# Paired stores, other banks for lower pixels and convolution, and a shared tap column in every strip

**Trace summary.** One profiled execution on the slowest core, in us unless ns is written; L12 is line 12 of the kernel. 1 busy time (PEld: TensorE's weight loads), 2 busy tenths in 40 slices (PEclk: granted clock), 3 DMA queues, 4 the chain that ended last, 5 costly groups with the idle time before them and its releaser, 6 DMA issues.

```text
span 930.8 us, 18524 instructions; the slowest of 8 cores (927.4 to 930.8 us)
## 1 busy us (share of the span) xinstructions
PE 894.1 (96%) x6831; PEld 529.9 (57%) x6831; DVE 822.7 (88%) x760; ACT 700.2 (75%) x1027; POOL 718.4 (77%) x376
## 2 busy tenths in 40 slices
PE   1989999999999999999999999999999999999997
PEld 0346655655655655655566566656666666666641
DVE  0664999999998999999999999999998989898997
ACT  4746788788778788878778777887778777777761
POOL 0001588889888889889889988998889888888875
PEclk9999999999999999999999999999999999999998
DMA  9918678777878877767888998877788888888764
GB/s 196 218 27 186 131 165 187 173 173 157 177 166 186 179 164 174 170 149 179 189 201 193 202 201 196 190 171 183 173 198 189 199 191 203 192 194 200 179 153 105
DMA packets 130397, 164.29 MB, mean 177 GB/s; under 512 B 18740, under 2 KB 101252, under 8 KB 130308
## 3 DMA queue, kind: packets, MB, share of 16 engines
q1 hardware_dynamic: 130020, 162.99, 78.8%
q10 hardware_dynamic: 288, 0.13, 0.0%
HBM read 25.96 MB, written 16.78 MB: 46 GB/s over the span
## 4 chain that ended last, share of the span: by engine, by line
PE 84%; DVE 5%; SPq 4%; DMA 3%; ACT 2%; issue 2%; POOL 1%; DVEq 0%; ACTq 0%; POOLq 0%
PE fresh L857 26%; PE sums L872 21%; PE mixed_h L844 13%; PE side L904 6%; PE side L829 6%; PE side L811 3%; DVE sums L1080 3%; PE side L823 3%; PE side L803 3%; DMA band<-plane 2%; PE sums L803 1%; SPq L392 1%; PE sums L811 1%; SPq L362 1%; SPq L360 1%
## 5 line engine op out<-in xcount | busy, mean ns | idle before, releaser
L1080 DVE SCALAR_TENSOR_TENSOR sums<-plane,w_dw_sb,sums 128x1024 f32<-128x1024 f32 (+1 forms) x506 | 594.1, 1210 | 51.6 <-ACT sums L641 44.8
L463 POOL TENSOR_TENSOR filtered<-copied_h,gains 128x1024 f32<-128x1024 f32 x121 | 287.1, 2373 | 34.7 <-ACT copied_h L603 31.0
L857 PEld LDWEIGHTS fresh<-sq,filtered 128*128 128x128 f32 x2032 | 245.8, 191 | 96.6 <-ACT plane L614 49.9
L857 PE MATMUL fresh<-sq,filtered 128*128 128x128 f32 x2032 | 292.3, 287 | 1.0 <-ACT plane L614 1.0
L872 PE MATMUL sums<-band,diagonals 96*32 96x512 f32 (+2 forms) x2064 | 228.3, 582 | 2.6 <-DMA band<-plane 2.2
L614 ACT COPY plane<-fresh 128x512 f32<-128x512 f32 x254 | 149.5, 589 | 43.6 <-PE fresh L857 39.2
L479 POOL TENSOR_TENSOR gate<-second,gate 128x1024 f32<-128x1024 f32 x63 | 149.1, 2367 | 9.3 <-ACT gate L661 0.8
L483 POOL TENSOR_TENSOR X<-projected,X 128x512 f32<-128x512 f32 x62 | 79.7, 1286 | 97.0 <-ACT projected L673 97.0
L470 POOL TENSOR_TENSOR second<-product,second 128x1024 f32<-128x1024 f32 x63 | 150.5, 2390 | 2.9 <-DVE second L1080 2.9
L844 PE MATMUL mixed_h<-w_in_sb,spectra 64*128 64x256 f32 x1024 | 145.2, 402 | 2.0 <-ACT spectra L597 1.1
L603 ACT COPY copied_h<-mixed_h 128x1024 f32<-128x1024 f32 x121 | 121.5, 1004 | 31.8 <-PE mixed_h L844 31.7
(11 more groups left out here) (100 smaller groups left out, 711.2 us busy)
## 6 DMA issues: line engine op xcount, KB each, us to landing
band<-plane SPq DMA_DIRECT2D x756, 130.0 KB, 2.5
band<-plane SPq DMA_DIRECT2D x136, 129.8 KB, 2.4
X<-in_x SPq DMA_DIRECT2D x64, 256.0 KB, 5.4
result<-X SPq DMA_DIRECT2D x126, 128.0 KB, 2.5
stat_x<-in_x SPq DMA_DIRECT2D x32, 256.0 KB, 5.9
X<-plane SPq DMA_DIRECT2D x12, 130.0 KB, 2.5
filtered<-in_w SPq DMA_DIRECT2D x1, 288.0 KB, 6.3
sq<-in_square SPq DMA_DIRECT2D x2, 64.0 KB, 6.7
```

Source lines behind the costliest of these rows:

```text
L463: nc.gpsimd.tensor_tensor(filtered[:, u % UNITS, :, :], copied_h[:, u % 2, :, :], gains[:, :].unsqueeze(1).broadcast_to([128, 4, 2 * HID]) ...
L857: last = nc.tensor.matmul(bank[:, r, :], filtered[:, u % UNITS, 2 * (r % 2) + r // 2, HID * c:HID * c + HID], to_pixels, start=True, stop= ...
L1080: nc.vector.scalar_tensor_tensor(out=goes, in0=window(n, c, tap, row, rows), scalar=w_dw_sb[:, c, tap:tap + 1], in1=there, op0=ALU.mult, o ...
```

**Starting point.**

| what | value |
|---|---|
| median time of 3 runs | 932.61 us |
| profiled execution: time, span | 932.6 us, 930.8 us |
| busy: PE, VectorE, ScalarE, GpSimd | 894.1, 822.7, 700.2, 718.4 us |
| granted clock of the eight cores | 0.995 to 0.998 |
| a step at 301 to 315 us (strips 0 to 25: ten whole VectorE taps) | 13.72 us |
| a step at 546 to 560 us (strips 26 to 41: nine whole taps and three of two rows) | 13.30 us |
| a step at 741 to 754 us (strips 42 to 59: nine whole taps, no first convolution) | 12.31 us |
| VectorE, one tap of 1024 elements / of 256 | 1286 / 484 ns |
| TensorE waiting on `fresh` to be emptied, at the weight load | 49.9 us, 62 times |

**Task.**

```python
# x: (32, 64, 128, 128) float32, NCHW
x = x + conv3x3(sign(groupnorm(x)), sign(w0))              # first layer, 64 -> 64 channels
h = einsum('oc,bchw->bohw', w_in, groupnorm(x))            # 64 -> 256 channels
hf = rfft2(h in 8x8 patches) * fft_params                  # a gain for each channel and frequency
h = irfft2(hf)
h = conv3x3_depthwise(h, w_dw)                             # 256 channels, 9 taps each
x1, x2 = split(h, 2, axis=1)
x = x + einsum('oc,bchw->bohw', w_out, gelu(x1) * x2)      # 128 -> 64 channels
```

**Modification.** Stores of two strips go out as one pair of transfers. The second readings of images 2 and 3 (sums for the mean, on ScalarE) move earlier, several of them to the steps that fill the pipeline, and the signs to even steps. All strips below 60 have a fourth block in `band`, so that TensorE does tap 5 too. All of them share the column dx = 1: VectorE does its last two rows in strips below 42, and its last row in strips 42 to 59. The first convolution goes to `fresh`; the pixels of the lower unit (q = 1) go to the two mixing banks. On TensorE the projection moves from between the two lower pixels to the end of the step, behind the convolution, and ScalarE's copies follow in that order. GpSimd's order stays.

```diff
-STAT_LEAD, SIGN_LEAD, CONV_LEAD, STEP_LEAD = 36, 21, 19, 1
+SIGN_LEAD, CONV_LEAD, STEP_LEAD = 22, 19, 1
+PAIRED_STORES = N - 8
+FIRST_STATS = X_RING + 3
+SLOTS_STATS = {0: (19, 20), 1: (21, 22), 2: (23, 24), 3: (25,), 5: (26,), 9: (27,), 13: (28,), 17: (29,), 21: (30,), 25: (31,)}
...
-FOURTH = N - STAT_LEAD - 2
 SHARED_ROW = 6
+LATE_ROW = 7
-ORDER = "BBBBBABABA"
-FOURTH_ORDER = "BBBBABBBA"
-SHARED_ORDER = "BBBBaBaBaBAA"
+ORDER = "BBBBaBaBaBAA"

 def fourth_copy(n):
-    return FOURTH <= n < TAIL
+    return n < TAIL
...
-def shared(n):
-    return fourth_copy(n) and n < SHARED_STRIPS
+def middle_row(n):
+    return PS if not fourth_copy(n) else SHARED_ROW if n < SHARED_STRIPS else LATE_ROW
...
+        def pixel_bank(n, q, c):
+            if q and FIRST_FRAMES <= n + 1 < LAST and (c == 0 or "conv" in side_work(n + 1)):
+                return mixed_bank[c]
+            return fresh[:, :, :]
...
+            def store_group(g):
+                sp.wait_ge(result_done, 2 * g + 2)
+                for p in range(2):
+                    sp.dma_start(rows_in(out, p, 2 * g, 2), group_x(g)[64 * p:64 * p + 64]).then_inc(stored[g % X_RING], 16)
...
-            def conv_part(m, t):
-                pool.wait_ge(side_free, USES[t, "C"])
-                nc.gpsimd.tensor_tensor(flat(strip_x(m)), from_side[:, :], flat(strip_x(m)), ALU.add).then_inc(x1_done, 1)
+            def conv_part(m):
+                pool.wait_ge(conv_kept, m - FIRST_CONVS + 1)
+                nc.gpsimd.tensor_tensor(flat(strip_x(m)), from_fresh[:, :], flat(strip_x(m)), ALU.add).then_inc(x1_done, 1)
...
             sign_part(STRIPS // 2 + 1)
+            stat_part(X_RING)
             keep_turned(USES[-1, "T"])
+            stat_part(X_RING + 1)
...
             keep_spectrum(0, USES[-1, "D"])
+            stat_part(X_RING + 2)
...
                 if real(t - 1):
                     keep_pixels(t - 1, 1, 0)
+                if t < FIRST_FRAMES:
+                    stat_part(work["stats"][1])
+                if real(t - 1):
+                    keep_pixels(t - 1, 1, 1)
+                if "conv" in work:
+                    keep_conv(work["conv"])
                 if real(t - 4):
                     keep_projection(t - 4)
-                if real(t - 1):
-                    keep_pixels(t - 1, 1, 1)
...
-                if "conv" in work:
-                    keep_conv(work["conv"], t)
...
             def mix(n, q):
+                if q == 0 and FIRST_FRAMES <= n - 1:
+                    pe.wait_ge(kept, 4 * (n - 2) + (4 if "conv" in side_work(n - 1) else 3))
...
-            def pixels(n, q, c, bank=fresh):
+            def pixels(n, q, c, bank=None):
...
-                pe.wait_ge(kept, 4 * n + 2 * q + c - (1 if n == LAST and q + c else 0))
+                if q and FIRST_FRAMES <= n + 1 < LAST:
+                    pe.wait_ge(copied, 2 * (n + 1 - FIRST_FRAMES) + 2)
+                    if c and "conv" not in side_work(n + 1):
+                        pe.wait_ge(kept, 4 * n + 2)
+                elif q + c == 0 and FIRST_FRAMES <= n < LAST and "conv" in side_work(n):
+                    pe.wait_ge(conv_kept, n + CONV_LEAD - FIRST_CONVS + 1)
+                else:
+                    pe.wait_ge(kept, 4 * n + 2 * q + c - (1 if n == LAST and q + c else 0))
...
-                    there = SHARED_ROW - 4 if dx and q and shared(n) else 4
+                    there = middle_row(n) - 4 if dx == 1 and q and n < TAIL else 4
...
                     pixels(t - 1, 1, 0)
                 if 0 < t < FIRST_FRAMES:
                     first_conv(CONV_LEAD + t)
-                if real(t - 4):
-                    project(t - 4)
                 if real(t - 1):
                     pixels(t - 1, 1, 1)
                 if "conv" in work:
-                    side_bank(USES[t, "C"])
-                    conv(side[:, :], work["conv"]).then_inc(side_full, 1)
+                    pe.wait_ge(kept, 4 * (t - 1) + 2)
+                    conv(fresh[:, :, :].rearrange("p r w -> p (r w)"), work["conv"]).then_inc(conv_full, 1)
+                if real(t - 4):
+                    project(t - 4)
```

More of the change, by code:

```diff
@@ L33 @@
 UNITS = 3
-STAT_LEAD, SIGN_LEAD, CONV_LEAD, STEP_LEAD = 36, 21, 19, 1
+SIGN_LEAD, CONV_LEAD, STEP_LEAD = 22, 19, 1
 FIRST_FRAMES = 3
+PAIRED_STORES = N - 8
 FIRST_CONVS = CONV_LEAD + FIRST_FRAMES
-FIRST_STATS = STAT_LEAD // 2
+FIRST_STATS = X_RING + 3
+SLOTS_STATS = {0: (19, 20), 1: (21, 22), 2: (23, 24), 3: (25,), 5: (26,), 9: (27,), 13: (28,), 17: (29,), 21: (30,), 25: (31,)}
 FIRST_SIGNS = (SIGN_LEAD + 1) // 2
@@ L58 @@
 ADDED_TAP = 8
-ORDER = "BBBBBABABA"
-FOURTH_ORDER = "BBBBABBBA"
-SHARED_ORDER = "BBBBaBaBaBAA"
+ORDER = "BBBBaBaBaBAA"
 def fourth_copy(n):
-    return FOURTH <= n < TAIL
+    return n < TAIL
 def band_copies(n):
     return sum(16 if fourth_copy(m) else 12 for m in range(n % BAND_RING, n + 1, BAND_RING))
-def shared(n):
-    return fourth_copy(n) and n < SHARED_STRIPS
+def middle_row(n):
+    return PS if not fourth_copy(n) else SHARED_ROW if n < SHARED_STRIPS else LATE_ROW
 def vector_ops(n):
-    fourth = fourth_copy(n)
-    taps = {"A": iter([tap for tap in A_TAPS if not fourth or tap != FOURTH_TAP]), "B": iter(range(SEED_TAP + 1, ADDED_TAP)),
+    taps = {"A": iter([tap for tap in A_TAPS if tap != FOURTH_TAP]), "B": iter(range(SEED_TAP + 1, ADDED_TAP)),
             "a": iter(SHARED_TAPS)}
-    rows = {"A": (0, PS), "B": (0, PS), "a": (SHARED_ROW, PS - SHARED_ROW)}
-    order = SHARED_ORDER if shared(n) else FOURTH_ORDER if fourth else ORDER
-    return [(int(which == "B"), next(taps[which]), *rows[which]) for which in order]
+    rows = {"A": (0, PS), "B": (0, PS), "a": (middle_row(n), PS - middle_row(n))}
+    return [(int(which == "B"), next(taps[which]), *rows[which]) for which in ORDER]
 TAIL_ORDER = "0000000" "11111212122" "L2L2R2LRLRLRLLRRR"
@@ L124, in side_work @@
         out["step"] = t + STEP_LEAD
[L125 to L131, removed]
+    out["stats"] = SLOTS_STATS.get(t, ())
+    if t % 2 == 0 and 0 <= t < N - SIGN_LEAD:
         out["sign"] = (t + SIGN_LEAD) // 2
@@ L156, in bank_uses @@
         for name, there in (("M", "mean" in work), ("S0", "spread_mean" in work), ("S1", "spread" in work),
-                            ("T", "step" in work), ("D", "step" in work), ("P", t >= 4), ("C", "conv" in work)):
+                            ("T", "step" in work), ("D", "step" in work), ("P", t >= 4)):
             if there:
@@ L192, in preact_layers @@
         product = sb("product", [128, PS, W])
-        from_side = sb("from_side", [128, BANK])
+        from_fresh = sb("from_fresh", [128, BANK])
         projected = sb("projected", [128, BANK])
@@ L233, in preact_layers @@
         last_bank = [fresh[:, :, :].rearrange("p r w -> p (r w)"), mixed_h[:, 0].rearrange("p a b -> p (a b)")]
+        mixed_bank = [mixed_h[:, p].rearrange("p a b -> p (a b)").rearrange("p (r w) -> p r w", w=W) for p in range(2)]
+        def pixel_bank(n, q, c):
+            if q and FIRST_FRAMES <= n + 1 < LAST and (c == 0 or "conv" in side_work(n + 1)):
+                return mixed_bank[c]
+            return fresh[:, :, :]
         mixed_sums = mixed_h[:, :, :, :].rearrange("p a b c -> p (a b c)").rearrange("p (y x) -> p y x", x=W)
@@ L268, in preact_layers @@
         side_free = sem("side_free")
+        conv_full = sem("conv_full")
+        conv_kept = sem("conv_kept")
         x1_done = sem("x1_done")
@@ L375, in upper_rows @@
                     for room in range(5):
-                        sp.wait_ge(stored[room], 128)
+                        sp.wait_ge(stored[room], 64)
                 elif n >= BAND_RING:
@@ L389, in load @@
                 if g >= X_RING:
-                    sp.wait_ge(stored[g % X_RING], 64 * (g // X_RING))
+                    sp.wait_ge(stored[g % X_RING], 32 * (g // X_RING))
                 for p in range(2):
@@ L403, in _ @@
                 load(g)
-            for g in range(X_RING, X_RING + STAT_RING):
+            for g in range(X_RING, FIRST_STATS + STAT_RING):
                 load_stat(g)
+            def store_group(g):
+                sp.wait_ge(result_done, 2 * g + 2)
+                for p in range(2):
+                    sp.dma_start(rows_in(out, p, 2 * g, 2), group_x(g)[64 * p:64 * p + 64]).then_inc(stored[g % X_RING], 16)
             def store(n):
@@ L414, in _ @@
                     lower_rows(t - 2)
+                if t < FIRST_FRAMES:
+                    load_stat(work["stats"][0] + STAT_RING)
                 if real(t - 1):
                     upper_rows(t - 1)
-                if real(t - 4):
+                if t < FIRST_FRAMES:
+                    load_stat(work["stats"][1] + STAT_RING)
+                if real(t - 4) and t - 4 < PAIRED_STORES:
+                    if t % 2:
+                        store_group((t - 4) // 2)
+                elif real(t - 4) and t < LAST:
                     store(t - 4)
@@ L421, in _ @@
                     load((t + 26) // 2)
```

(28 more changed lines are left out.)

**Predicted.** The prediction took a loop of waits over TensorE, ScalarE and GpSimd, 14.77 us a turn, to bound steps with a convolution: 50 us there plus some 3 us for moved readings, 932.6 + 53 gives 986 us, range 962 to 1003.

**Effect.** Slower: a run takes 5.0% more time than it did.

The changed kernel takes 979.77 us (median; 979.26 to 980.06), the kernel before 933.36 us on the same chips. The ratio is 1.050, 95% interval 1.048 to 1.052: slower by 5%. One of the executions of before, at 982.65 us, fell in a disturbed state of the chip and is left out of the ratio.

A forecast was written before the change was run, and what follows sets the result against it.

The forecast's parts named there:

- the ring: Project, residual, second frame, convolution add, join, product, copy, lower pixels, convolution, back to project: one turn per step, 14.77 us.
- One turn: Steps with a convolution: 9.04 us from project's start to next product, then 1.15, 1.01, 1.06 and 2.51; sum 14.77 us.
- the filling: Steps that fill the pipeline: statistics readings moved there may cost some 3 us, called a guess.
- The step that failed: Lower pixels on TensorE: may now start only after ScalarE's copy of the second mixing; before, they didn't wait for it.
- The 41 steps with a convolution: About 25 early steps grow by 1.05 us and 16 middle ones by 1.47: 50 us.
- Late strips: Late steps, lacking the convolution and its add: stay near 12.3 us.
- the 53 us of the forecast: Whole kernel: total slowdown added to 932.6 us, giving 986 us.
- its term: Early and middle steps: the longer turn of waits was to cost 50 us.
- The saving: TensorE in early strips: alone would gain 0.42 us in some 26 steps, 11 us.
- The 920 us: Whole kernel: time if product or copy runs early enough that the loop never closes, leaving TensorE's saving alone.

**Why the prediction was right, and where one of its steps failed.**

The prediction said 986 us (962 to 1003), slower, because a ring of waits over three engines would set the step. The kernel took 979.8 us, 5.0% slower, and the ring is the main cause: of the 46.7 us between the two profiled executions, 41.5 lie in the steps 5 to 45, which run the first convolution and which the ring sets.

**The cause.** The change puts the projection matmuls at the end of TensorE's step, behind both lower pixel groups (the return of the lower four rows to pixels) and the first convolution. GpSimd's fixed list has the residual (the add of the projection to x), ahead of the second frame (the gains on half of the mixing), the convolution add and the next join (the add of ScalarE's product to the tap sums). ScalarE's product (one depthwise tap) needs the join to have freed its buffer, ScalarE's copy of the mixing stands behind the product, and the lower pixels need that copy. So the end of TensorE's step leads, one step later, to its own lower pixels. One turn takes 14.61 us in the trace after, link by link, while TensorE's own work needs some 13.3 us (531.94 us busy in 40 steps). Putting the projection and ScalarE's copy of it back between the lower pixels, and nothing else, brought the changed kernel from 979.8 to 934.2 us. Leaving TensorE's list as changed and swapping GpSimd's residual and second frame brought it to 929.9 us. Putting ScalarE's copy of the mixing ahead of its product, in the changed kernel, brought the median step to 13.4 us as well, and the time to 946.1 us, with the rest in the filling and in a few long steps. Moving the projection and its copy in the kernel before, with no other part of the change, cost 186 us (1119.4 in a single execution, against 933.7); 79 of them lie in 24 early steps at a granted clock of 0.99, and part of the rest in middle steps at a lower clock. GpSimd, which holds 58% of the chain that ended last after the change, got no more work: it was busy 718.4 us before and 718.5 us after. VectorE's 16 us more (822.7 to 838.6 us) are not the cause, since VectorE has the same list in the two kernels that came back to 934.2 and 929.9 us.

The Trainium skill, in TensorE: Matmul & The Clock Gate, under "Architectural detail: the array is 16× 32×32, not 1× 128×128", calls the queues of ScalarE and VectorE strict first-in, first-out, and GpSimd's so for each of its cores. The trace agrees: GpSimd idled 2.55 us ahead of a residual whose operand wasn't there, with the second frame, which doesn't need that operand, standing behind it; swapping the two gained 50 us.

**The step that failed.** The prediction said that the new order closes the ring because lower pixels may "now start only when ScalarE has copied the second mixing", and that before they "didn't wait for that copy". This was wrong. Before, the lower pixels waited for the single bank `fresh` to be emptied, and ScalarE does that emptying after the same copy. The ring was there all along. The emptying stands in the timeline of before between the end of the copy (304.06) and the start of the first lower pixels (304.86):

```profile
304.12 0.59 ACT L614 COPY plane<-fresh 128x512 f32<-128x512 f32 x1
```

Projection to product, product, copy, emptying and first lower pixels need 9.04 + 1.15 + 1.01 + 0.59 + 1.06 = 12.85 us there, hidden under TensorE's 13.72 us; ScalarE even waited 0.66 us for TensorE at the copy. The kernel before with the projection moved last has no lower pixels in the mixing banks, and yet the ring binds, with a step of 16.80 us. Read from the links of the two timelines, the new banks even shorten the ring, to 14.60 us; no kernel changed the banks alone. What made the ring bind is the place of the projection.

**The sizes.** One turn was put at 14.77 us and measured 14.60: the product hands over to the copy after 1.05 us instead of 1.15, and both pixel groups together take 1.86 us instead of 2.05, while the copy takes 1.14 us to the pixels instead of 1.01. The 41 steps with a convolution were to cost 50 us; of these, steps 5 to 45 cost 41.5 (20.4 early, 21.1 in the middle), for the smaller ring. The filling, for which the prediction guessed that moved statistics readings cost 3 us, cost 7.7. By the first product 3.7 us were lost, where ScalarE waits 5.93 us for the load of a moved reading, with pixel copies behind it and TensorE idle for 4.75 us. The rest comes from one later step of 18.10 us, 3.5 us more than a turn of the ring: the taps (depthwise matmuls) waited 2.25 us for a transfer with the DMA engines full, and then took 4.85 instead of 3.22 us in a stretch with a granted clock of 0.72. Whether the early readings or the fourth block of `band`, the plane copies for the taps, filled the DMA engines there was not tried. Late strips were to stay near 12.3 us and moved by 0.5 us in 17 steps. So the 53 us of the forecast against the measured 46 come out partly by luck: the ring cost some 8 us less than its term, the filling nearly 5 us more.

**The saving.** The saving that was forecast for TensorE is there, but buried: its busy time in steps 5 to 45 fell by 12.3 us, while its idle time there rose from 1.3 to 55.1 us. The 920 us that the prediction gave for a ring that never closes were not reached by opening it either. With GpSimd's residual and second frame swapped the median early step is 13.31 us instead of 13.73, but a filling 3.3 us longer than before and single steps of up to 16.9 us behind late transfers give part of it back, and 929.9 us is left, 0.4% below before (0.2 to 0.6%).

The Trainium skill, in Perfetto Trace Analysis, under "Matmuls", advises to rotate independent groups through different banks so that emptying one overlaps the next. The change does that for the lower pixels, and the trace agrees as far as the bank goes: the weight loads' waits for `fresh` to be emptied, 49.9 us before, fell to under 1 us, and the 4.7 us that the matmuls on `fresh` now wait are one wait in the filling. The waits of before lay under the projection that still ran: TensorE idled only 1.3 us in the steps 5 to 45 before, so that there was next to nothing to gain by their end. In their place the lower pixels now wait 45.7 us for ScalarE's copy, with TensorE idle.

**What to carry to other kernels.**

Before moving an operation in one engine's list, follow it to the engine that consumes it and read what stands behind the consumer in that list; if the path comes back to the moved operation one step later, add up one turn and compare it with the busiest engine's step. Filler work placed between a producer's input and the producer lengthens the turn, even where it makes the producer's own engine denser. Such a ring can be opened in any of its lists: here each of the three tried lists did it, and two independent neighbours, GpSimd's residual and second frame, gave the fastest of the three kernels.

**What the runs showed of the hardware that was not expected.**

A short wait of TensorE can cost more than its length. After waits for late transfers of 2.25 us (the changed kernel) and 3.45 us (the changed kernel with ScalarE's copy ahead of its product) the granted clock of the stretch fell to 0.72 and 0.71, that is, part of it ran at the lower of its two levels, 1.2 instead of 2.4 GHz; the same taps took 4.85 and 6.20 us instead of 3.22, and the step was 3.5 and 6.3 us longer than a typical one of its kernel. The same was seen behind a wait that the profile puts down to VectorE: after 3.12 us of it, in the kernel with the copy ahead of the product, the taps took 4.91 us, at a granted clock of 0.66. Not every such wait brings it: in the changed kernel with GpSimd's frame first, taps of a late step waited 2.29 us for a transfer and ran at a granted clock of 1.00, in 3.43 us like their neighbours.

In the single execution of the kernel before with the projection moved last, two stretches of 150 us with nearly the same busy time of TensorE, 126.3 and 125.3 us, had granted clocks of 0.99 and 0.87, and steps of 16.8 and mostly 18 to 20 us. What tells the two stretches apart was not found.
